# A decoder layer whose self attention keeps the value blocks stationary and streams the exponentials, with new orders of loads and instructions

## The edit

`attend` exchanges its operands: 32 columns of the value blocks are the stationary operand (18 that are wanted and 14 of what follows, for which `VM` gets 16 more columns at its end), 64 columns of `PT` stream, and head group g writes partitions 32 g to 32 g + 31. The result has the channels on partitions, so ScalarE copies it to `U_sb`, four transposes turn it back, and `divide_o` reads the transposed bank. The columns of Wo and bv are reordered on the host to match. The second half of x and the rope table are loaded before the weights of `fold_qk`; the semaphores `k_rotated` and `q_rotated` give way to those of the banks; and the lists of calls of all four engines, with `MISC`, have new orders, of which the beginnings are shown.

```diff
-MISC = ["ln1_0", "row", "k_0", "q_0", "ln1_1", "ln1_2", "v_0", ...
+MISC = ["ln1_0", "k_0", "q_0", "row", "ln1_1", "ln1_2", "v_0", ...
...
-        VM = sb("VM", [P, B, BLK, 2 * (D1 + 1)])
+        VM_flat = sb("VM", [P, B * BLK * 2 * (D1 + 1) + 16])
+        VM = VM_flat[:, 0:B * BLK * 2 * (D1 + 1)].rearrange("p (b g c) -> p b g c", b=B, g=BLK)
+        U_sb = raw[:, 2432:2432 + 2 * CH].rearrange("p (r t) -> p r t", r=2)
...
             load("aw", attn_raw, attn_w.rearrange("p k d -> p (k d)")[:, 0:5 * D])
+            load_x(1)
+            load("rope", rope_sb[:], rope)
             load("xk", wk_raw, xw_k)
             load("xq", wq_raw, xw_q)
-            load_x(1)
-            load("rope", rope_sb[:], rope)
...
+            def copy_u(quad):                                    # ScalarE
+                if quad == 0:
+                    act.wait_ge(ctx_lo, 1)
+                if quad >= 2:
+                    released(act, f"tu_{quad - 2}")
+                ps, free = misc_read(act, f"pv_{quad}")
+                nc.scalar.copy(U_sb[:, quad % 2, :], ps[:, :]).then_inc(free, 1)
...
             def divide_o(quad):                                  # VectorE
-                ps, free = misc_read(dve, f"pv_{quad}")
-                v = ps[:, 0:2 * H1 * (D1 + 1)].rearrange("p (c e) -> p c e", e=D1 + 1)
+                ps, free = misc_read(dve, f"tu_{quad}")
+                v = ps[:, :].rearrange("p (c w) -> p c w", w=32)[:, :, 0:2 * (D1 + 1)]
+                v = v.rearrange("p c (h e) -> p c h e", h=2)
...
             def attend(quad):                                    # TensorE
-                w = 2 * (D1 + 1)
-                for g in range(G):
-                    for pp in range(2):
-                        for a in range(2):
-                            for b2 in range(2):
-                                r = slice(b2 * S, (b2 + 1) * S)
-                                t, c = (2 * pp + a) * P + b2 * S, (8 * pp + 2 * g + a) * w
-                                ins = mm(ps[r, c:c + w], PT[:, (4 * quad + g) % NPT, t:t + S],
-                                         VM[:, 4 * quad + 2 * pp + b2, 2 * g + a, :], start=True, stop=True)
+                for pp in range(2):
+                    for a in range(2):
+                        for b2 in range(2):
+                            t = (2 * pp + a) * P + b2 * S
+                            for g in range(G):
+                                w = ((4 * quad + 2 * pp + b2) * BLK + 2 * g + a) * 2 * (D1 + 1)
+                                ins = mm(ps[32 * g:32 * (g + 1), t:t + S], VM_flat[:, w:w + 32],
+                                         PT[:, (4 * quad + g) % NPT, t:t + S], start=True, stop=True)
...
+            def transpose_u(quad):
+                released(pe, f"pv_{quad}")
+                ps, full = claim(f"tu_{quad}")
+                for c in range(4):
+                    ins = nc.tensor.transpose(ps[:, c * P:(c + 1) * P], U_sb[:, quad % 2, c * P:(c + 1) * P], ident)
+                ins.then_inc(full, 1)
...
+            transpose_xn(0)                                      # TensorE, start of its list
+            keys(0)
+            queries(0)
             fold_qk()
-            transpose_xn(0)
             fold_vo()
             row_bias()
-            keys(0)
-            queries(0)
+            score_pair(0)
             transpose_xn(1)
             transpose_xn(2)
-            score_pair(0)
             values(0)
```

More of the change, by code:

```diff
@@ L53 @@
 ORDER = list(range(RT, KT)) + list(range(RT)) + list(range(RT)) + list(range(RT, KT))
-MISC = ["ln1_0", "row", "k_0", "q_0", "ln1_1", "ln1_2", "v_0", "k_1", "q_1", "k_2", "q_2", "kx_0", "kx_1",
[5 rows of a table removed]
+MISC = ["ln1_0", "k_0", "q_0", "row", "ln1_1", "ln1_2", "v_0", "k_1", "q_1", "k_2", "q_2", "kx_0", "kx_1",
[5 rows of a table added]
 LN = [f"ln1_{q}" for q in range(4)] + ["ln2_0", "ln2_1", "ln3_0", "ln3_1"]
@@ L197, in decoder_layer @@
         xnT_hi = sem("xnT_hi")
-        k_rotated, q_rotated = sem("k_rotated"), sem("q_rotated")
         k_masked = sem("k_masked")
@@ L339, in mask_k @@
             def mask_k(quad):
-                pool.wait_ge(k_rotated, quad + 1)
+                released(pool, f"k_{quad}")
                 pool.wait_ge(k_masked, quad)
@@ L395, in _ @@
             inverse_std(0)
+            inverse_std(1)
             rest_attn()
             rest_ctx()
-            inverse_std(1)
             inverse_std(2)
@@ L404, in _ @@
             split_chunk(2)
+            mask_k(2)
             split_chunk(3)
-            mask_k(2)
             split_chunk(4)
+            add_rows()
             split_chunk(5)
-            add_rows()
             split_chunk(6)
+            mask_k(3)
             split_chunk(7)
-            mask_k(3)
             split_chunk(8)
             split_chunk(9)
-            split_chunk(10)
             x2_bias(0)
             inverse_std(4)
+            split_chunk(10)
             split_chunk(11)
+            divide(16)
             split_chunk(12)
-            divide(16)
             divide(17)
@@ L427, in _ @@
             divide(21)
+            inverse_std(6)
             divide(22)
-            inverse_std(6)
             divide(23)
@@ L509, in mask_k @@
             def mask_k(quad):
-                act.wait_ge(k_rotated, quad + 1)
+                released(act, f"k_{quad}")
                 for i in range(HG):
@@ L562, in _ @@
             spread_bv()
+            copy_xnT(0)
+            mask_k(0)
+            wvo_float16()
             at_float16()
[L564 to L568, removed]
             copy_xnT(1)
             copy_xnT(2)
+            chunk_float16(0)
+            exponentials(0)
+            chunk_float16(1)
+            copy_v(0)
+            copy_t(0)
+            copy_t(1)
             chunk_float16(2)
-            copy_v(0)
+            mask_k(1)
             chunk_float16(3)
-            exponentials(0)
-            mask_k(1)
-            copy_t(0)
+            copy_kx(0)
             chunk_float16(4)
-            copy_t(1)
-            copy_kx(0)
-            chunk_float16(5)
[L581 to L587, removed]
+            copy_kx(1)
+            copy_kx(2)
+            exponentials(2)
+            copy_kx(3)
+            copy_vw(0)
+            chunk_float16(5)
             copy_xnT(3)
@@ L590, in _ @@
             copy_t(3)
+            exponentials(4)
+            copy_kx(4)
+            copy_u(0)
+            copy_t(4)
+            copy_t(5)
             exponentials(6)
[L592 to L595, removed]
+            chunk_float16(6)
             exponentials(8)
-            chunk_float16(8)
             copy_t(6)
             copy_t(7)
+            chunk_float16(7)
+            copy_t(8)
+            copy_u(1)
+            copy_t(9)
+            copy_o(0)
+            chunk_float16(8)
+            exponentials(10)
+            copy_v(1)
+            copy_o(1)
             chunk_float16(9)
[L601 to L604, removed]
             exponentials(12)
-            copy_o(0)
-            copy_o(1)
+            copy_kx(5)
             copy_t(10)
-            copy_v(1)
             exponentials(14)
-            copy_t(11)
             copy_kx(6)
             copy_kx(7)
+            copy_t(11)
             copy_t(12)
+            copy_vw(1)
             copy_t(13)
+            copy_vw(2)
+            copy_vw(3)
+            copy_xq(0)
+            chunk_float16(10)
+            copy_vw(4)
+            copy_u(2)
+            copy_t(14)
+            copy_t(15)
             chunk_float16(11)
+            exponentials(16)
+            copy_u(3)
             chunk_float16(12)
[L618 to L626, removed]
+            copy_o(2)
             exponentials(17)
             copy_t(16)
-            copy_o(2)
+            copy_kx(8)
+            exponentials(18)
+            copy_o(3)
+            copy_kx(9)
+            exponentials(19)
             copy_kx(10)
-            exponentials(18)
-            exponentials(19)
+            copy_t(17)
             copy_kx(11)
-            copy_t(17)
             copy_kx(12)
@@ L637, in _ @@
             copy_kx(14)
+            copy_t(18)
             copy_kx(15)
-            copy_vw(2)
             copy_xq(1)
-            copy_t(18)
-            copy_vw(3)
             copy_t(19)
+            copy_vw(5)
             exponentials(20)
-            copy_vw(4)
-            copy_vw(5)
+            copy_vw(6)
+            copy_vw(7)
             exponentials(21)
-            copy_vw(6)
+            copy_vw(8)
             exponentials(22)
-            copy_vw(7)
-            copy_vw(8)
+            copy_t(20)
             copy_vw(9)
             copy_vw(10)
-            copy_t(20)
             copy_t(21)
@@ L658, in _ @@
             copy_vw(12)
+            copy_xnT(6)
+            copy_t(22)
             copy_vw(13)
-            copy_t(22)
-            copy_xnT(6)
             copy_vw(14)
+            copy_vw(15)
             copy_t(23)
-            copy_vw(15)
```

(206 more changed lines are left out.)

## The computation

```python
x = x + attn(layernorm(x))          # q, k, v = proj + bias; rope; softmax(q k^T / sqrt(8)) v; Wo + bo
x = x + xattn(layernorm(x), ctx)    # softmax(q k^T / 8) v over 64 context rows; Wo + bo
x = x + ffn(layernorm(x))           # sum of 2 shared SwiGLU and 2 of 8 routed SwiGLU, F = 176
```

## Where the time went without the edit

| what | value |
|---|---|
| time, median of 3 runs | 176.93 us (176.77 to 177.66) |
| profiled execution, its own time | 177.43 us |
| span of the profiled execution | 175.6 us |
| busy TensorE (matmul) | 156.7 us, 89% |
| busy VectorE | 127.3 us, 72% |
| busy ScalarE | 98.7 us, 56% |
| busy GpSimd | 71.7 us, 41% |
| chain that ended last, by engine | PE 58%, DVE 26%, issue 6%, ACT 3%, DMA 3% |

### One profiled run, no edit

One profiled execution on the slowest core, in us unless ns is written; L12 is line 12 of the kernel. 1 busy time (PEld: TensorE's weight loads), 2 busy tenths in 40 slices (PEclk: granted clock), 3 DMA queues, 4 the chain that ended last, 5 costly groups with the idle time before them and its releaser, 6 DMA issues.

```text
span 175.6 us, 3879 instructions
## 1 busy us (share of the span) xinstructions
PE 156.7 (89%) x1505; PEld 98.0 (56%) x1505; DVE 127.3 (72%) x268; ACT 98.7 (56%) x180; POOL 71.7 (41%) x71
## 2 busy tenths in 40 slices
PE   7475699989999999998999997988996999999981
PEld 2263355536987665554456764645663666666661
DVE  5795784899899636876777566988697967666442
ACT  2434545869688954676375774535526455555550
POOL 3483221493552512145026201554435455555520
PEclk9999999999999999999999999999999999999997
DMA  4980222032220000000000000000000002000002
GB/s 130 356 292 4 66 79 60 2 86 63 60 65 26 4 0 4 0 0 0 4 2 4 2 0 0 4 0 4 2 0 2 4 0 60 4 0 0 0 4 60
DMA packets 6962, 6.37 MB, mean 36 GB/s; under 512 B 736, under 2 KB 5568, under 8 KB 6944
## 3 DMA queue, kind: packets, MB, share of 16 engines
q1 hardware_dynamic: 6544, 5.63, 10.5%
q10 hardware_dynamic: 400, 0.50, 1.0%
HBM read 5.60 MB, written 0.52 MB: 35 GB/s over the span
## 4 chain that ended last, share of the span: by engine, by line
PE 58%; DVE 26%; issue 6%; ACT 3%; DMA 3%; POOL 2%; POOLq 1%; DVEq 0%; ACTq 0%
PE bank L1084 6%; PE sc L1029 5%; PE bank L1282 5%; PE sc L1031 5%; PE sc L1030 5%; PE sc L1213 4%; PE sc L1152 4%; DVE xn_sb L710 4%; DVE mx L779 4%; PE bank L1166 3%; PE bank L1286 3%; DVE qG L889 3%; DMA x_sb<-x_dram 3%; PE bank L1268 3%; PE sc L1138 2%
## 5 line engine op out<-in xcount | busy, mean ns | idle before, releaser
L375 POOL TENSOR_TENSOR qG<-qG 128x512 f16<-128x512 f32 (+1 forms) x26 | 30.1, 1156 | 37.8 <-ACT qG L554 37.7
L547 ACT ACTIVATE qG<-sc 128x512 f32<-128x512 f32 (+1 forms) x28 | 16.7, 596 | 24.9 <-PE sc L1031 24.8
L889 DVE TENSOR_TENSOR qG<-sc,qG 128x512 f32<-128x512 f32 (+1 forms) x28 | 19.3, 690 | 13.1 <-PE sc L1031 12.6
L779 DVE TENSOR_REDUCE mx<-sc 128x16 f32<-128x1024 f32 (+1 forms) x16 | 15.2, 951 | 5.8 <-PE sc L1152 5.0
L554 ACT CAST qG<-qG 128x512 f16<-128x512 f32 (+1 forms) x28 | 17.1, 612 | 3.8 <-DVE qG L893 2.2
L1282 PEld LDWEIGHTS bank<-wd_sb,qG 128*128 128x128 f16 (+1 forms) x224 | 14.7, 98 | 6.3 <-ACT qG L554 0.7
L1282 PE MATMUL bank<-wd_sb,qG 128*128 128x128 f16 (+1 forms) x224 | 17.1, 219 | 0.6 <-ACT qG L554 0.6
L382 POOL TENSOR_TENSOR ex<-ex,rs 128x512 f32<-128x512 f32 x8 | 8.3, 1042 | 22.0 <-DVE rs L790 22.0
L536 ACT COPY PT<-bank 128x512 f32<-128x512 f32 x24 | 13.6, 590 | 5.1 <-PE bank L1166 3.4
L893 DVE TENSOR_TENSOR qG<-bank,qG 128x512 f32<-128x512 f32 x22 | 15.2, 692 | 0.8
L782 DVE TENSOR_TENSOR sh<-sc,mx 128x1024 f32<-128x1024 f32 (+1 forms) x16 | 15.3, 958 | 0.5
(11 more groups left out here) (132 smaller groups left out, 334.2 us busy)
## 6 DMA issues: line engine op xcount, KB each, us to landing
stage<-w_gate_dram SPq DMA_DIRECT2D x3, 256.0 KB, 5.7
stage<-w_up_dram SPq DMA_DIRECT2D x3, 256.0 KB, 2.6
stage<-w_down_dram SPq DMA_DIRECT2D x3, 256.0 KB, 2.7
x_sb<-x_dram SPq DMA_DIRECT2D x2, 256.0 KB, 5.4
out_dram<-x_sb SPq DMA_DIRECT2D x2, 256.0 KB, 2.3
qG<-ctxT_dram ACTq DMA_DIRECT2D x1, 384.0 KB, 4.5
sel_sb<-selector_dram SPq DMA_DIRECT2D x1, 352.0 KB, 5.5
qG<-attn_w_dram SPq DMA_DIRECT2D x1, 320.0 KB, 5.3
```

Source lines behind the costliest of these rows:

```text
L375: nc.gpsimd.tensor_tensor(hs[0:r, u % 2, 1, :], hh[0:r, u % 2, :], hs[0:r, u % 2, 0, :], ALU.subtract).then_inc(h_lo, 1)
L547: nc.scalar.activation(sg[0:r, u % 2, :], gbank(u)[0:r, :], ACT.Silu).then_inc(sg_ready, 1)
L779: link(nc.vector.reduce_max(m, v, AX.X))
L889: nc.vector.tensor_tensor(dst, ubank(u)[0:r, :], sg[0:r, u % 2, :], ALU.mult).then_inc(hu_ready, 1)
```

## A guess before measuring

Waits run mostly over VectorE until about 57 us, then over TensorE to 104 us. Sum: 176.9 - 1.5 (start) - 1.2 (self attention) + 0.2 (ScalarE copies) = 174.4 us, range 171.4 to 177.4.

## Timing with the edit

The kernel now needs 3.6% less time.

The changed kernel takes 171.12 us (median of 4 runs, 170.87 to 171.58) against 177.3 us (176.77 to 177.87) in the same comparison: a ratio of 0.9644, 95% interval 0.96 to 0.9689.

What follows compares the result with a forecast made beforehand.

Steps and rivals of the forecast that it cites:

- the start: Before self attention: keys and queries ahead of folds and bias row; of 4.5 us, about 1.5 us less reaches the end.
- the product: Self attention's four quads with exchanged operands and transposes: between 2.7 us less and 0.7 us more, taken as 1.2 us less.
- 0.2 us for ScalarE: Four added copies of 0.59 us in a stretch where ScalarE is busy 9.01 of 10 us; charged 0.2 us more.
- a weight fold of 1.96 us: Value and output weights' fold on TensorE, 1.96 us, moved from before the first keys to ahead of the first scores.
- The reason given: At the start: only about 1.5 of 4.5 us reaches the end, because VectorE's work up to 54 us is unchanged.
- the lower bound of 0.86 us: One quad's attention product, 2,048 columns: 0.86 us if four groups of 32 run side by side, 1.72 us on two.
- The copies as the way to a loss: Before each quad's division: copy 0.59 us plus transposes 0.44 us; two passes, 2.1 us, outweigh the gain; about 178.5 us; slower 0.17.

## Looking back

### Why the prediction fell short

It forecast the right direction and 2.5 us: 1.5 us from the start, 1.2 us from the product, less 0.2 us for ScalarE. 6.2 us came, a ratio of 0.9644 (0.96 to 0.9689).

**The main cause was not in the sum: TensorE's clock.** In the traced execution of the kernel before, matmuls of 256 columns started 0.21 us apart until 30.4 us of the span, which is 1.2 GHz, and 0.11 us apart afterwards, which is 2.4 GHz. In that of the changed one the granted clock was 0.51 from 10 to 14.5 us, 1.00 from there, and low again only from 21.2 to 24.6 us. The proof that this is worth microseconds: the kernel before with 18 useless matmuls in TensorE's early waits, its own work in the same order, ran at the upper level from 8 us on and took 172.39 us instead of 177.34 us, 5.0 us less. The same kind of filler took only 1.9 us from the changed kernel (171.12 to 169.24 us), since that had won most of it already. The clock's share of the gain is estimated as the difference, about 3 us of 6.2; the kernel before alone varied by more than 1 us, so the share is known to about that.

**The step that failed** was to take TensorE's early durations as the price of its work, so that the sum had no term for the clock; it measured about 3 us. The forecast moved a weight fold of 1.96 us from one place to another at that price; it is 0.87 us at the upper level. The trace of before had the sign in itself: one and the same pair of scores took 1.99 us at 21.73 us and 1.09 us at 33.90 us. The page's clock column, 1.00 throughout, hid it.

**Start and orders, forecast at 1.5 us less.** As waits removed they are worth little. At the upper level in both, the new loads and orders with the old product took 171.56 us against 172.39 us, 0.8 us less and within the spread. Their larger effect, as far as the runs tell, was on the clock, and needed both halves: with the new start alone the kernel took 175.89 us (ratio 0.9893), and its clock, up at 15 us, was low again from 21.8 to 28.7 us, where the old order behind the start left TensorE busy for only 1.3 of 5 us; with the old start and all the rest new the ratio was 0.9933. The reason given, that VectorE's unchanged work up to 54 us would hide most of an earlier start, agrees with the small 0.8 us.

**Product, forecast at 1.2 us less, with 0.2 us for ScalarE.** The mechanism was right and the size too small: 1.0 us net was forecast, and at the upper level the exchange alone took the kernel from 171.56 to 169.24 us, 2.3 us less. A quad's product went from 1.98 to 1.03 us, close to the lower bound of 0.86 us that assumed four column groups side by side, so they do overlap nearly fully; the transposes cost 0.59 us instead of 0.44 us. In TensorE's own time that is 0.8 to 1.4 us for four quads. The remainder, some 0.9 to 1.5 us, is beyond it; a wait of 0.9 us for the division, which of these two kernels only the one with the old product has, fits, but was not tested alone.

**The copies as the way to a loss** did not come true. ScalarE was busy 9.20 of 10 us from 50 to 60 us, about as before (9.01), and the transposes waited for a copy once, for 0.8 us. The 178.5 us given for this way did not follow from its own terms: 2.1 us on top of the forecast of 174.4 us are 176.5 us.

What stays open: how the three shares would stand in another order of taking them apart (the fillers add work of their own), why the clock rose at 14.5 us in the changed kernel and only at 30.4 us before, although there TensorE had been busy almost without a gap from 21.1 to 29.7 us; why a wait of 2.80 us was followed by a fall in the changed kernel and not in the one with the old product; and why the latter lost the clock from 39.5 to 46 us in its traced execution, with TensorE busy. Which orders keep the clock up is seen here, not explained.

### To carry to other kernels

Before pricing a move of TensorE work, compare one shape's duration or the spacing of equal matmuls early and late in the trace: where the early ones take twice as long, the clock is a term of the sum, and it may be larger than the waits that the change removes. A reordering can gain by raising TensorE's clock earlier, and lose that gain where the clock falls again behind it, so read both from the trace of the new order; one stretch without gaps did it here in one kernel and not in another. To separate an order from the clock, put useless matmuls into the waits of both kernels and compare those.

### What the runs showed of the hardware

- TensorE was busy for 17.5 of the 22.9 us from 7.5 to 30.4 us and still stood at the lower level, with waits of 2.6, 1.0, 2.5 and 1.1 us before 21.2 us; with 18 useless matmuls in these waits it was at the upper level from 8 us.
- The clock can fall while the engine is busy: in an execution of the changed kernel with the old product (176.24 us) the granted clock went to 0.50 at about 39.5 us, with TensorE busy for all of the 9 us from 37 to 46.
- Four column groups of 32 work side by side: 32 products of 64 f32 columns took 1.03 us, where the rate of two groups (0.86 us for 1,024 columns) would give 1.72 us. Their records start four at a time, 0.056 us after the four before; those of the old product, 18 columns each, start two at a time, 0.058 us apart, so the new product does twice as many at once in the same beat. The Trainium skill (TensorEngine Tiling (Array Packing), Theoretical Speedup) allows up to four times for a dimension of 32; the trace agrees: one group at a time would take 3.44 us by the same rate, an estimate, and 1.03 us is 3.3 times less.
- VectorE's first normalisation, two instructions of 128 x 128 f32, took 3.53 us before, beside two long GpSimd subtractions, and 0.60 us after, where these came later. The new start alone gave 0.60 us too, and the old start with all the rest new 3.61 us. These are the two kernels' lines, first before, with the two subtractions:

```profile
7.33 3.53 DVE L710 TENSOR_SCALAR xn_sb<-x_sb,mv,rstd 128x128 f32<-128x128 f32 x2
7.31 1.39 POOL L331 TENSOR_TENSOR attn_w_sb<-qG,attn_w_sb 128x640 f16<-128x640 f32 x1
8.66 2.12 POOL L337 TENSOR_TENSOR ctx<-qG,ctx 96x1024 f16<-96x1024 f32 x1
```

and after:

```profile
7.46 0.60 DVE L724 TENSOR_SCALAR xn_sb<-x_sb,mv,rstd 128x128 f32<-128x128 f32 x2
```

That is why the first transposes began at 8.21 instead of 11.01 us. The Trainium skill (SBUF — State Buffer, SBUF: two separate sides) says that VectorE, in some of its instructions, and GpSimd contend for a shared pair of ports, which one of them holds for a whole instruction while the other blocks. The trace agrees: VectorE's instructions end at 10.86 us, as the second subtraction does at 10.78 us, with 2.9 us lost; that the ports are the cause, no run here shows by itself.
